# The dense rows of a top layer stacked three times into one fp32r chunk, with three fetch slots

### Which function is being tuned?

```python
z = _L0_rec_ref(e, w0, w1, w2, b0, b1, b2)      # per layer: relu(einsum('bhd,bkd,hks->bsd', x0, xk, W) + b)
...
h = jnp.concatenate([z, dense_ctx], axis=1)     # 256 + 16 columns
h = jnp.maximum(h @ W_top1 + b_top1, 0.0)       # 272 -> 512
h = jnp.maximum(h @ W_top2 + b_top2, 0.0)       # 512 -> 256
y = h @ W_top3                                  # 256 -> 1
```

### What was edited?

The 16 dense rows and their 16 weight rows are laid out three times, as 48 rows. Of the values, the first 16 rows become low parts and the others high parts; of the weights, the last 16 rows become low parts. One fp32r product over 48 rows then adds low x high, high x high and high x low. ScalarE makes the high parts, VectorE subtracts for the low ones: of the weights once ahead of the loop, of the values once for each 256 samples. The weights as loaded share the memory of `h1`. The gathered rows have three slots where there were four.

```diff
+DENSE_ALL = 3 * DENSE
...
-FETCH_SLOTS = 4
+FETCH_SLOTS = 3
...
-        dense_sb = sb("dense_sb", [DENSE, 2, TOP_N])
+        dense_sb = sb("dense_sb", [DENSE_ALL, 2, TOP_N])
+        dense = sb("dense", [DENSE_ALL, TOP_N], F32R)
...
-        wt1d_sb = sb("wt1d_sb", [DENSE, TOP1])
+        wt1d_parts = sb("wt1d_parts", [DENSE_ALL, TOP1], F32R)
...
+        wt1d_sb = h1[0:DENSE_ALL, 0:TOP1 // TOP_N, :].rearrange("p m n -> p (m n)")
...
-                    pool.wait_ge(x0_saved[t % 2], 48 * ((t - FETCH_SLOTS) // 2 + 1))
+                    pool.wait_ge(x0_saved[(t - FETCH_SLOTS) % 2], 48 * ((t - FETCH_SLOTS) // 2 + 1))
...
-                    pe.wait_ge(dense_landed[b % 2], 16 * (b // 2 + 1))
+                    pe.wait_ge(dense_ready, b + 1)
...
-                    mm = nc.tensor.matmul(top_ps[:, k, :], wt1d_sb[:, cols], dense_sb[:, b % 2, :],
+                    mm = nc.tensor.matmul(top_ps[:, k, :], wt1d_parts[:, cols], dense[:],
                                           start=False, stop=True)
...
-                        mm = nc.tensor.matmul(ps, wt1d_sb[:, cols], dense_sb[:, b % 2, :], start=False, stop=False)
+                        mm = nc.tensor.matmul(ps, wt1d_parts[:, cols], dense[:], start=False, stop=False)
...
+            pe.wait_ge(wt1d_ready, 1)
...
+            def dense_low_part(b):
+
+                dve.wait_ge(dense_high, b + 1)
+                nc.vector.tensor_tensor(dense[0:DENSE, :], dense_sb[0:DENSE, b % 2, :], dense[0:DENSE, :],
+                                        ALU.subtract).then_inc(dense_ready, 1)
...
+            dve.wait_ge(wt1d_high, 1)
+            low = slice(2 * DENSE, DENSE_ALL)
+            nc.vector.tensor_tensor(wt1d_parts[low, :], wt1d_sb[low, :], wt1d_parts[low, :],
+                                    ALU.subtract).then_inc(wt1d_ready, 1)
...
                 half_lo_part(s, 1, 1, 0)
+                if s > 0 and s % TOP_TILES == 0:
+                    dense_low_part(s // TOP_TILES - 1)
                 product(s, 1, 3)
...
+            dense_low_part(s // TOP_TILES - 1)
...
+            def dense_high_part(b):
+                act.wait_ge(dense_landed[b % 2], 16 * (b // 2 + 1))
+                if b > 0:
+                    act.wait_ge(h1_done, 2 * b)
+                nc.scalar.copy(dense[:], dense_sb[:, b % 2, :]).then_inc(dense_high, 1)
...
+            act.wait_ge(top_landed, 64)
+            nc.scalar.copy(wt1d_parts[:], wt1d_sb).then_inc(wt1d_high, 1)
...
                 take_slice(s, 2, 4)
+                if s % TOP_TILES == TOP_TILES - 1:
+                    dense_high_part(s // TOP_TILES)
                 half_hi_part(s, 2, 2, 0)
...
-        "dense_t": given["dense_ctx"].T,
+        "dense_t": np.concatenate([given["dense_ctx"].T] * 3),
...
-        "wt1d": t1[2 * P:],
+        "wt1d": np.concatenate([t1[2 * P:]] * 3),
```

More of the change, by code:

```diff
@@ L249, in build @@
         dense_landed = [sem(f"dense{k}_landed") for k in range(2)]
+        dense_high = sem("dense_high")
+        dense_ready = sem("dense_ready")
+        wt1d_high = sem("wt1d_high")
+        wt1d_ready = sem("wt1d_ready")
         rows_gathered = [sem(f"rows_gathered{k}") for k in range(FETCH_SLOTS)]
```

### Where does the old version spend its time?

One profiled execution on the slowest core, in us unless ns is written; L12 is line 12 of the kernel. 1 busy time (PEld: TensorE's weight loads), 2 busy tenths in 40 slices (PEclk: granted clock), 3 DMA queues, 4 the chain that ended last, 5 costly groups with the idle time before them and its releaser, 6 DMA issues.

```text
span 1239.7 us, 13444 instructions
## 1 busy us (share of the span) xinstructions
PE 1169.7 (94%) x4176; PEld 784.6 (63%) x4176; DVE 1134.7 (92%) x810; ACT 830.2 (67%) x958; POOL 1042.4 (84%) x483
## 2 busy tenths in 40 slices
PE   0468999999999999999999999999999999999998
PEld 0145666666666666767666666766766666676765
DVE  2268999999999999999999999999999999899985
ACT  1146866777777776667776776776677767767753
POOL 6657999999999988889999998889999999756762
PEclk9779999999999999999999999999999999999999
DMA  7878887778887987687888887878887898776410
GB/s 216 153 167 196 181 181 181 174 173 172 183 176 166 187 177 165 146 187 165 177 187 173 182 166 164 172 163 177 181 184 163 171 184 175 168 158 141 117 41 1
DMA packets 136958, 204.32 MB, mean 165 GB/s; under 512 B 77426, under 2 KB 83110, under 8 KB 124342
## 3 DMA queue, kind: packets, MB, share of 16 engines
q1 hardware_dynamic: 120270, 188.68, 70.4%
q10 hardware_dynamic: 6376, 12.14, 3.4%
q0 software_dynamic: 10240, 2.64, 2.3%
HBM read 191.13 MB, written 12.26 MB: 164 GB/s over the span
## 4 chain that ended last, share of the span: by engine, by line
PE 64%; DVE 17%; issue 8%; DMA 5%; POOL 2%; ACT 2%; SPq 1%; DVEq 0%; ACTq 0%; POOLq 0%
PE z L452 20%; PE z L464 8%; PE z L479 8%; PE z L466 8%; DVE prod L704 8%; PE z L489 5%; PE z L491 5%; PE z L501 5%; DVE half_lo L728 5%; DVE half_prod L714 4%; DMA x_spread<-x_dram 3%; POOL gathered L398 2%; DMA x_dram<-x 1%; PE z L524 1%; PE z L535 1%
## 5 line engine op out<-in xcount | busy, mean ns | idle before, releaser
L409 POOL TENSOR_TENSOR lo<-prod,hi 128x2048 fp32r<-128x2048 f32 x159 | 734.4, 4619 | 97.9 <-ACT hi L899 73.1
L704 DVE TENSOR_TENSOR prod<-x_slice,x_spread 128x2048 f32<-128x2048 f32 x224 | 510.8, 2281 | 20.0 <-DMA x_spread<-x_dram 12.9
L452 PE MATMUL z<-prod,w_sb 128*128 128x512 f32 x896 | 411.8, 600 | 49.2 <-DVE prod L704 49.2
L398 POOL DMA_INDIRECT gathered<-table,idx x320 | 307.8, 962 | 80.7 <-issue 67.6
L899 ACT CAST hi<-prod 128x2048 fp32r<-128x2048 f32 x160 | 305.0, 1906 | 67.8 <-DVE prod L704 65.8
L452 PEld LDWEIGHTS z<-prod,w_sb 128*128 128x128 f32 x896 | 172.2, 193 | 219.0 <-issue 207.5
L911 ACT CAST half_hi<-half_prod 128x1024 fp32r<-128x1024 f32 x192 | 194.8, 1015 | 170.3 <-DVE half_prod L714 152.1
L464 PE MATMUL z<-hi,w_lo 128*128 128x512 f32 x640 | 256.9, 401 | 16.2 <-ACT hi L899 16.2
L728 DVE TENSOR_TENSOR half_lo<-half_prod,half_hi 128x1024 fp32r<-128x1024 f32 x192 | 233.7, 1217 | 23.6 <-ACT half_hi L911 23.3
L466 PE MATMUL z<-hi,w_hi 128*128 128x512 f32 x640 | 254.5, 398 | 0.0
L714 DVE TENSOR_TENSOR half_prod<-x_slice,x_spread 128x1024 f32<-128x1024 f32 x192 | 235.7, 1228 | 3.3
(11 more groups left out here) (51 smaller groups left out, 460.1 us busy)
## 6 DMA issues: line engine op xcount, KB each, us to landing
x_spread<-x_dram SPq DMA_DIRECT2D x64, 1024.0 KB, 7.2
x_spread<-x_dram SPq DMA_DIRECT2D x160, 256.0 KB, 6.1
x_rot<-x_dram SPq DMA_DIRECT2D x32, 768.0 KB
x_rot<-x_dram SPq DMA_DIRECT2D x32, 384.0 KB
x_dram<-x ACTq DMA_DIRECT2D x64, 128.0 KB, 4.4
x_left<-x_dram SPq DMA_DIRECT2D x96, 80.0 KB
x_right<-x_dram SPq DMA_DIRECT2D x96, 80.0 KB
x_left<-x_dram SPq DMA_DIRECT2D x32, 192.0 KB
```

The costliest lines, as they stand in the source:

```text
L398: pool.indirect_dma_start(gathered[:, slot, k, :], None, table, bass.IndirectOffsetOnAxis(idx[:, t * FETCHES + k:t * FETCHES + k + 1], 0)) ...
L409: nc.gpsimd.tensor_tensor(lo[:, slot], prod[:, PROD_SLOT[at]], hi[:, slot], ALU.subtract).then_inc(lo_made[layer, g], 1)
L452: mm = nc.tensor.matmul(z[layer][:], w, prod[0:rows, slot, k, :], start=(start and k == 0), stop=(stop and c == chunks[-1]))
L704: nc.vector.tensor_tensor(prod[0:ROWS0 if layer == 0 else P, slot, 0:len(chunks), :], left, right, ALU.mult).then_inc(made[layer, g], 1)
```

### How long did it take before?

| what | value |
|---|---|
| time, median of 3 runs | 1240.73 us (1238.28 to 1241.66) |
| profiled execution, its own time | 1241.51 us |
| its span in the profile | 1239.7 us |
| TensorE (PE) busy | 1169.7 us, 94% |
| weight loads (PEld) busy | 784.6 us, 63% |
| VectorE (DVE) busy | 1134.7 us, 92% |
| ScalarE (ACT) busy | 830.2 us, 67% |
| GpSimd (POOL) busy | 1042.4 us, 84% |
| chain that ended last | PE 64%, DVE 17%, issue 8%, DMA 5% |

### What happened to the run time?

Run time stayed within half a per cent, down by 0.36%.

| | before | after |
|---|---|---|
| median, 8 runs each | 1241.1 us (1236.57 to 1243.47) | 1234.75 us (1233.31 to 1236.73) |
| ratio | | 0.9964, 95% interval 0.9952 to 0.9975 |
| profiled execution, its own time; span | 1241.51 us; 1239.7 us | 1233.7 us; 1231.9 us |

The change made the kernel faster by 0.36% by the recorded ratio: 4.5 us, with an interval of 3.1 to 6.0 us. The direction is clear, the size is less so.

The account below looks back on a forecast made before the run. From about 425 us on TensorE was taken to bound the kernel, with VectorE leading in 55 to 250 us. Terms -4.8 + 0.3 = -4.5 us, leaning a little to the larger saving, gave 1235.5 us, between 1230 and 1240 us.

Parts of the forecast that it names:

- a sum of -4.5 us: Whole kernel: -4.8 us from the shorter dense passes and +0.3 us from the added VectorE subtracts.
- a small lean to a larger saving: First top layer: if 48 rows spare the cost of switching chunks, 16 x 0.6 = 9.6 us saved; forecast leaned slightly there.
- Each pass was to save 0.30 us: Dense passes of the first top layer: each falls from 0.82 to 0.52 us.
- the cost of going to a chunk of few rows and back: Around each dense pass: about 0.2 us on either side, expected to stay because 48 rows are not the full 128.
- bounded by a 0.2 us weight load: Dense pass, if 48 rows spare the switching cost: its 0.2 us weight load sets its time, saving 16 x 0.6 = 9.6 us.
- All 16 passes lie on the path: First top layer, three times in the loop and once in the drain, four passes each: every shortening moves the end.
- +0.3 us in all: Four VectorE subtracts of 256 columns, about 0.29 us each; only the first, ahead of 425 us, counts.
- The split of the weights was to be free: Start of the kernel: it falls into the 11.43 us in which VectorE stands idle before its first product.
- the copies were to have slack: ScalarE: as many copies as subtracts, four, have slack there and add nothing to the sum.
- the third slot was to be without effect: Fetch of gathered rows: the third slot frees long before it is wanted, so no cost.
- the forecast's case for a slower kernel: Copies delay casts, 4 x 0.6 us; threefold loads at the start 1.5 us; passes gain nothing: 1244.6 us; slower 0.05.
- the 4.8 us of the sum: Dense passes in loop and drain: 16 x 0.30 = 4.8 us saved.

### Why the prediction held, and where one step of it missed

The main cause of the measured gain is the shorter dense pass: one fp32r instruction in place of two fp32 ones, 16 times on a path that TensorE bounds. In the chain of waits a pass fell from 0.62 to 0.31 us, together 16 x 0.31 = 5.0 us. With only these passes put back to fp32, and the 48 rows, the copies, the subtracts and the three slots kept, the kernel took 1240.8 us, ratio 1.0022 (1.0013 to 1.0031) to the kernel before, while the change as a whole gave 0.9964 (0.9952 to 0.9975).

**Forecast: 1235.5 us, between 1230 and 1240 us, from a sum of -4.5 us and a small lean to a larger saving.** Measured were 1234.75 us, and 4.5 us less by the ratio. That the sum agrees to a tenth is partly chance: two of its terms were off in opposite directions, as told below, and the size of the gain lies between 3.9 and 6.35 us by which runs of the kernel before it is held against.

**Each pass was to save 0.30 us, as the cost of going to a chunk of few rows and back was expected to stay.** It saved 0.31 us in the pass. The fp32 product of pooled values behind a dense pass stayed at 0.63 us, against 0.43 us without a dense pass in front. With zeros added to make the dense chunk 128 rows, the two extra 0.2 us were gone: from one dense pass to the next 0.55 us, against 0.94 us with 48 rows and 1.25 us before, and the kernel took 1230.39 us, ratio 0.9935 (0.9921 to 0.9950). With 16 or 48 rows the dense weights began to load 0.33 us after the loads ahead of them had ended, with 128 rows 0.03 us after. The Trainium skill states on the page "TensorEngine Tiling (Array Packing)", section Key Properties, that changing the tiling mode drains TensorE. The 0.2 us at each border of a 16-row or 48-row chunk, and their absence with 128 rows, agree with that if such a chunk runs in a tiling mode of its own, which no run here shows.

**If the border cost went away, a pass was to be bounded by a 0.2 us weight load.** With 128 rows it was cheaper than its load: it cost 0.55 - 0.43 = 0.12 us, and the load took 0.19 us. The trace has that load from 1200.64 us on, beside the pooled product, which is recorded until 1201.01 us.

**All 16 passes lie on the path, in the loop and in the drain.** They do. Compared by the start of the same ScalarE instruction in the two profiles, the lead of the changed kernel grows by 1.35 to 1.38 us in each of the three rounds of the top layers in the loop. In the last round, in the drain, it grows from 6.54 to 7.8 us, by 1.3 us. This is 0.32 to 0.35 us a pass.

**An instruction added to VectorE was to count only ahead of 425 us, where the chain of waits runs on VectorE: +0.3 us in all. This step missed, and the term was 1.35 us.** The first subtract cost 0.34 us, near the forecast. Behind the second and the third the lead fell by 0.3 us and was back by the next top layers; in the kernel with the fp32 passes, where those layers bring nothing, it went from 1.17 to 0.85 and back to 1.23 us at the second. The fourth, in the first drain step, took 1.12 us where the three others took 0.40 us, and lay on the chain: TensorE's stall there grew from 2.14 to 3.19 us, and 1.01 us were lost. The forecast read the chain of 500 to 800 us, where TensorE has no stalls, and took it for the drain too, in which VectorE leads again through ScalarE's casts. Moved by a few instructions, to a moment in which GpSimd is idle, the subtract took 0.40 us and the stall was 2.14 us again; the kernel took 1232.7 us, ratio 0.9952 (0.9937 to 0.9966), an interval that overlaps that of the whole change, so it is the trace that shows this 1 us.

**The split of the weights was to be free, the copies were to have slack, and the third slot was to be without effect.** The split ended at 21.8 us, 12.19 us ahead of VectorE's first product, which started at 33.95 us for 33.96 us before. The four copies on ScalarE, which the forecast's case for a slower kernel priced at 0.6 us each, took 0.40 to 0.41 us, and the lead of the changed kernel moves by no more than 0.01 us across any of them. The kernel before with three slots and nothing else had ratio 1.0003 (0.9992 to 1.0013).

**What balances the miss.** By the leads the 16 passes brought 1.35 + 1.38 + 1.38 + 1.26 = 5.4 us, more than the 4.8 us of the sum, and the subtracts cost 0.34 + 1.01 = 1.35 us, more than its 0.3 us. The net of 4.0 us is inside the measured 3.1 to 6.0 us. The two profiles differ by 7.8 us, and the rest of that, 3.75 us, was there by the third step, ahead of any dense pass. Profiles of four other kernels were 1.4 to 1.7 us ahead of the kernel before at the same place, three of them with the change's own start and one, at a ratio of 1.0003, with the three slots alone, so this is taken for scatter of the start, and the threefold loads, for which the same counter-case had 1.5 us, show no cost there. The 0.5 us between this net and the ratio stay open.

### What carries over to other kernels?

Price a small matmul by the distance from its neighbours' starts, with and without it, and not by its own duration: here a dense product of 16 rows in fp32 cost 0.82 us between full chunks of 128, 48 rows in fp32r 0.51 us and 128 rows, 80 of them zeros, 0.12 us, so filling the chunk up to the full height was worth more (0.39 us) than the change of precision was (0.31 us). A chain that is one engine's in the middle of a kernel says nothing of the drain: read the stalls of the drain by themselves before an instruction is added there. A single pair of profiles can differ by microseconds in the first steps, so gains are read from the differences between marks, and not from the spans.

### What did the runs show of the hardware?

A subtract of VectorE with both operands in SBUF took 0.40 us in the loop of the changed kernel, where GpSimd's own subtractions ended before it or at most 0.03 us after its start. It took 0.40 us as well in the kernel that has it later in the drain, where GpSimd stood idle. It took 1.12 to 1.13 us in the drain of the three kernels in which a GpSimd subtraction was under way, and in each of the three it ended 0.27 to 0.28 us after that one. VectorE's neighbouring subtraction with one operand in PSUM took its usual 1.22 us in the same stretch. This fits a lock between the two engines. The Trainium skill describes one on the page "SBUF — State Buffer", section "SBUF: two separate sides": a VectorE operation with two SBUF inputs and a GpSimd operation that reads SBUF take a shared pair of ports in turn, each for a whole instruction. Which instruction of GpSimd held what was not tested by itself.

The same stall of TensorE had two endings. After 2.14 us of it in the kernel before, the granted clock was 0.86 in the 12 us from 1186 us on, part of them at the lower level of 1.2 GHz, and a pass of 512 columns took 0.43 us for a time where it takes 0.23 us. After 2.14 us in the kernel with the later subtract it was 0.86 as well, in the 12 us from 1181 us on. After 2.15 us in the kernel with only the three slots the clock stayed whole, as its windows show (busy us of PE, PEld, DVE, ACT and POOL with counts, then the granted clock, DMA share and GB/s):

```profile
1180.00:1200.00 20.00, 17.85 (x64) 11.60 (x62) 18.23 (x14) 13.86 (x16) 10.79 (x3) 1.00 0.19 48
```

In the step of this stall that profile gained 1.6 us on the kernel before (its lead grew from 2.01 to 3.57 us), though the three slots alone gave it a ratio of 1.0003, so a stall of this length brought scatter between these profiles.
